# Performer features of queries and keys from plain float32 operands

## The chip, the cores and the metric

The kernel runs on one core of a Trainium2 chip. The metric is the device time of one execution, in microseconds. Before the change it is 1058.45 us, the median of 3 runs (1058.41 to 1059.62).

## The reference

The reference is one layer over 32 sequences (batches) of 256 tokens with 256 features in float32: a causal linear attention with random features (16 heads of 16, 64 features each) from the normed `x` to a context, added to `x`; then a block with a low-rank key and value projection, an attention across the 16 heads of each token, an output projection and 8 gated experts, added again. What the change touches is the making of the features:

```python
q, k = heads(layernorm(x)) * 256 ** -0.25, heads(ctx) * 256 ** -0.25
proj_q, proj_k = q @ random_features, k @ random_features        # 16 -> 64 per head
h_k = -0.5 * sum(k * k)                                          # the half norm of a key
q_kernel = exp(proj_q)
k_kernel = exp(h_k - max(h_k) + proj_k)
out = causal_scan(q_kernel + 1e-4, k_kernel + 1e-4, v)           # numerators / denominators
```

## The kernel before

Each engine has its program written out by hand. A batch `b` is one sequence; its work is cut into named steps (`fkp_(b)`, `fk_(b)`, `fq_(b)`, `X00_(b)`, ...), and each engine's list gives the order in which the steps of several batches follow each other. Batches 0 to 5 are listed singly; from there `slot(n)`, one per engine, is repeated and holds steps of some six batches at different stages. Steps signal each other by semaphores: `up(step, b)` counts, `at(step, b)` is waited for. Only the waits that the orders don't already imply are written.

The way of the features: VectorE turns the keys (`c_t_`, line 1543) and the normed queries (`x_t_`, line 1825) into `c_raw` and `x_raw`, 128 partitions by 512, in which each band of 32 partitions holds the two heads of a pair. ScalarE copies them to the rounded type (`k_hi_` 978, `q_hi_` 1124), GpSimd subtracts to get the low parts (`k_lo_` 495, `q_lo_` 573). The half norms of the keys, two per pair, are rounded by ScalarE (`h_hi_`), their low part is made by VectorE (`h_lo_`, 1798), both are turned (`h_tr_`, 1597) and copied (`h_t_`, 1033). The weights are `random_features` twice per band, scaled, also with a low part (`f_hi`, `f_lo`).

TensorE then multiplies in the rounded type (float32r): `feature_products` (2469) makes three rounds, high by high, low weight by high, high by low, each of four matmuls of 32 rows by 128 columns with 512 streamed columns, one per row tile and PSUM bank. For the keys a fourth round, `norm_products` (2477), adds the half norms over the same banks. ScalarE takes the exponentials from the banks (`ek0_` to `ek3_`, `eq0_` to `eq3_`), GpSimd adds the small constant (`pk0_` to `pk3_`, `pq0_` to `pq3_`), and the scores of the next slot use them: `scores` (2487, 2492) in plain float32 on tiles of 64 by 64, then `attend` (2499) in plain float32 on tiles of 128 by 32. The expert, projection and head products (2454 to 2456, 2517, 2518) are in the rounded type with three passes each.

TensorE's slot is: mm13, mm10, kv1, o, mm11, mm12, X00, X01, X11, X10, av0, av1, s, mm00, mm01, hn_t, mm02, av2, fkp, fk, av3, pv, h2_t, mm03, nt_t, dn, qq, fq, mm0g, o_tr, mm1g, kv0. `fkp_` waits for a z sum of an older batch (`b01`), `fq_` for `q_lo` and `o_x`. VectorE adds the experts' products to `z` (1528). PSUM banks are shared by hand (`BANK`); a bank of the features is later that of a transpose or of a product.

Of the kernel before, what the change touches and what calls it, by code (L numbers as in the profile page):

```python
# [5 lines left out]
F32 = mybir.dt.float32  # L6
F32R = mybir.dt.float32r
# [4 lines left out]
P = 128  # L12
# [4 lines left out]
M = 64  # L17
# [62 lines left out]
def build(nc, x_d, ctx_d, gx_d, gf_d, rf_d, g1_d, wq_d, bq_d, wdn_d, bdn_d, wup_d, bup_d,  # L80
          wo_d, bo_d, g2_d, wg_d, bg_d, we_d, out_d):
    ctx = ExitStack()
    with ctx:
# [21 lines left out]
        f_hi, f_lo, w_h = sb("f_hi", [P, P], F32R), sb("f_lo", [P, P], F32R), sb("w_h", [P, P], F32R)  # L105
# [29 lines left out]
        with ExitStack() as early:  # L135
            stage_q, stage_o = sb_early("stage_q", [P, C, D]), sb_early("stage_o", [P, C, D])
            stage_d = sb_early("stage_d", [P, C, 2 * R])
            stage_u, stage_b = sb_early("stage_u", [P, 2 * D]), sb_early("stage_b", [P, 2 * D])
            stage_f = sb_early("stage_f", [P, P])
# [27 lines left out]
        xn, x_raw, c_raw = sb("xn", [P, T, D]), sb("x_raw", [P, C * L]), sb("c_raw", [P, C * L])  # L167
        q_hi, q_lo = sb("q_hi", [P, C * L], F32R), sb("q_lo", [P, C * L], F32R)
        k_hi, k_lo = sb("k_hi", [P, C * L], F32R), sb("k_lo", [P, C * L], F32R)
        h2e, h_raw = sb("h2e", [P, T, PAIRS, 32]), sb("h_raw", [P, C * L])  # L170
        h_t = sb("h_t", [P, C * L], F32R)
# [4 lines left out]
        with ExitStack() as early:  # L176
# [18 lines left out]
            signal("once_pool0", "one_tri tri_low ident f_scale f_hi f_lo"),  # L195
            signal("pool0", "k_lo q_lo"),
            signal("pool1", "var_e rstd q_r v1"),
            signal("pool2", "pk1 m01 m10"),
            signal("pool3", "pq1 m00 m11"),
            signal("pool4", "pq0"),  # L200
            signal("pool5", "pq2"),
            signal("pool6", "pq3"),
            signal("pool7", "pk3"),
            signal("pool8", "x1 var_f r_f g_r"),
            signal("pool9", "d_v v_bd"),
            signal("pool10", "o_n z_y z0"),
            signal("pool11", "yb ms_e r2"),
            signal("pool12", "share gate"),
# [3 lines left out]
            signal("act1", "h_t ek0"),  # L212
            signal("act2", "k_hi"),
            signal("act3", "xn q_hi eq0"),
            signal("act4", "ek3 eq1 x001 x100"),
            signal("act5", "ek2 eq2 x000 x110"),
            signal("act6", "ek1 x011 nt0"),
            signal("act7", "eq3 x010 x111 nt1"),
            signal("act8", "x101"),
            signal("act9", "hn ht_hi d_hi q_bd"),  # L220
            signal("act10", "y p_bd ot_hi"),
            signal("act11", "k_bd"),
            signal("act12", "sq h2n h2_hi gexp"),
            signal("once_dve0", "zero_f first_least first_most first less_first clear least_ least stabilizer kept less wo_hi wdn_hi"),
            signal("keys_dve0", "key_sums"),
            signal("dve0", "h_lo h_tr"),
            signal("dve1", "c_t"),
            signal("dve2", "q_st q_bn x_t"),
            signal("dve3", "y01 y10 den_s den_d den o_x"),
            signal("dve4", "y00 y11"),  # L230
            signal("dve5", "g_st g_bn ht_lo"),
            signal("dve6", "d_lo q_t v_t p_t o_tok"),
            signal("dve7", "bqq smax ssub s_rec"),
            signal("dve8", "bkv0 k_t ot_lo"),
            signal("dve9", "bkv1"),
            signal("dve10", "y2 h2_lo"),
            signal("dve11", "ga gm grec a0g a11 b11 a12"),
            signal("dve12", "a1g a10 b10 b12 a13"),
            signal("dve13", "a00 b00 a01 b01 a02 b02 a03"),
            signal("once_pe0", "first_turned first_all most_turned stab_all"),  # L240
            signal("pe0", "fkp fk fq X00 X10"),
# [165 lines left out]
        def _(pool):  # L407
# [83 lines left out]

            @per_batch
# [77 lines left out]
            @per_batch  # L570
            def q_lo_(b):
                pool.wait_ge(*at("q_hi", b))
                pool.tensor_tensor(q_lo[:, :], x_raw[:, :], q_hi[:, :].bitcast(F32), ALU.subtract).then_inc(*up("q_lo", b))  # L573

            @per_batch
# [15 lines left out]
            def pk3_(b):  # L591
                if b in (2, 3, 4):
                    pool.wait_ge(*at("ek3", b))
# [30 lines left out]
            def feature_loads_():  # L624
                pool.wait_ge(*at("zero_f"))
                for n in range(8):
                    pool.dma_start(stage_f[HD * n:HD * (n + 1), M * (n % 2):M * (n % 2 + 1)], rf_d).then_inc(*rf_in.up(0))

            def f_scale_():
                pool.wait_ge(*rf_in.at(0))  # L630
                pool.tensor_scalar(stage_f[:, :], stage_f[:, :], QK_SCALE, 1.0, ALU.mult, ALU.mult).then_inc(*up("f_scale"))

            def f_hi_():
                pool.wait_ge(*at("f_scale"))
                pool.tensor_copy(f_hi[:, :], stage_f[:, :]).then_inc(*up("f_hi"))

            def f_lo_():
                pool.wait_ge(*at("f_hi"))
                pool.tensor_tensor(f_lo[:, :], stage_f[:, :], f_hi[:, :].bitcast(F32), ALU.subtract).then_inc(*up("f_lo"))
# [8 lines left out]
            def slot(n):  # L648
                gate_(n - 1)
                k_lo_(n + 4)  # L650
# [12 lines left out]
                q_lo_(n + 4)  # L663
# [16 lines left out]
            k_lo_(0)  # L680
            q_r_(0)
            f_scale_()
            f_hi_()
            q_lo_(0)
            f_lo_()
# [11 lines left out]
            k_lo_(1)  # L697
# [4 lines left out]
            q_lo_(1)  # L702
# [10 lines left out]
            k_lo_(2)  # L713
# [7 lines left out]
            q_lo_(2)  # L721
# [11 lines left out]
            k_lo_(3)  # L733
# [8 lines left out]
            q_lo_(3)  # L742
# [7 lines left out]
            k_lo_(4)  # L750
# [18 lines left out]
            q_lo_(4)  # L769
# [10 lines left out]
            k_lo_(5)  # L780
# [9 lines left out]
            q_lo_(5)  # L790
# [7 lines left out]
            k_lo_(6)  # L798
# [23 lines left out]
            q_lo_(6)  # L822
# [13 lines left out]
            k_lo_(7)  # L836
# [6 lines left out]
            q_lo_(7)  # L843
# [10 lines left out]
            k_lo_(8)  # L854
# [9 lines left out]
            q_lo_(8)  # L864
# [15 lines left out]
            k_lo_(9)  # L880
# [9 lines left out]
            q_lo_(9)  # L890
# [19 lines left out]
        def _(act):  # L910
# [40 lines left out]
            def h_hi_(b):  # L951
# [6 lines left out]
                act.activation(h2e[:, :, :, 0:2].bitcast(F32R), half_norms(b), ACT.Copy).then_inc(*up("h_hi", b))  # L958
# [12 lines left out]

            @per_batch
# [56 lines left out]

            @per_batch  # L1030
            def h_t_(b):
                act.wait_ge(*at("h_tr", b))
                act.activation(h_t[:, :], h_raw[:, :], ACT.Copy).then_inc(*up("h_t", b))
# [2148 lines left out]
```

## Time and profile before

| | us |
|---|---|
| median of the runs | 1058.45 |
| the profiled execution | 1063.04 |
| its span in the trace | 1061.3 |
| TensorE busy | 984.1 |
| VectorE busy | 885.9 |
| GpSimd busy | 793.3 |
| ScalarE busy | 763.1 |

The profile is one execution. PE is TensorE, PEld its weight loads (which overlap PE), DVE VectorE, ACT ScalarE, POOL GpSimd.
### The profile page before, as it was taken

What the parts mean: (1) busy time and instruction counts of PE and PEld (TensorE: products, weight loads), DVE (VectorE), ACT (ScalarE), POOL (GpSimd) and SP (SyncE); (2) the same over time, 40 slices, a digit from 0 to 9 for tenths busy, and PEclk for the clock granted to TensorE, in tenths of its full rate; (3) what the DMA queues carried; (4) which work ended last, traced back from release to release, by engine and by line L of the source; (5) the groups of instructions that cost most, each with busy time, mean ns of one, the idle gap of its engine ahead of it and who ended that gap; (6) DMA issues with size and microseconds to landing.
All of it is one profiled execution on the core that took longest, in us unless ns stands there. A gap on an engine that the chain in (4) does not pass through costs nothing.

```text
span 1061.3 us, 35315 instructions
## 1 busy us (share of the span) xinstructions
PE 984.1 (93%) x14918; PEld 824.8 (78%) x14918; DVE 885.9 (83%) x1860; ACT 763.1 (72%) x1628; POOL 793.3 (75%) x1275
## 2 busy tenths in 40 slices
PE   0467899999999999999999999999999999999998
PEld 0346678888878888888888888888888888888787
DVE  6777888888988888889888888888888889887887
ACT  5669876678777777877767777776777877776541
POOL 4478887777878778778787877778778777887551
PEclk9989999999999999999999999999999999999999
DMA  9600001100111100101110000011100101100000
GB/s 294 188 22 22 29 15 32 32 12 22 32 32 32 32 21 23 32 22 32 32 32 32 13 31 24 30 32 32 32 29 15 32 22 32 32 22 12 12 12 31
DMA packets 39439, 38.89 MB, mean 37 GB/s; under 512 B 3953, under 2 KB 39025, under 8 KB 39281
## 3 DMA queue, kind: packets, MB, share of 16 engines
q1 hardware_dynamic: 38896, 36.59, 11.0%
q8 instruction: 118, 1.93, 0.8%
q0 software_dynamic: 384, 0.04, 0.1%
q14 instruction: 41, 0.33, 0.1%
HBM read 28.23 MB, written 8.39 MB: 35 GB/s over the span
## 4 chain that ended last, share of the span: by engine, by line
PE 65%; POOL 14%; DVE 9%; ACT 4%; DMA 4%; issue 3%; SPq 1%; POOLq 0%; ACTq 0%
PE ps L2454 12%; PE ps L2456 11%; PE ps L2455 11%; PE ps L2499 7%; PE ps L2487 6%; PE ps L2469 4%; PE ps L2448 4%; PE ps L2533 3%; DMA c_in<-in_ctx 3%; PE ps L2509 2%; PE ps L2524 2%; DVE z L1528 2%; PE ps L2492 2%; DVE hk L1866 1%; POOL x L466 1%
## 5 line engine op out<-in xcount | busy, mean ns | idle before, releaser
L1528 DVE SCALAR_TENSOR_TENSOR z<-ps,gate,z 128x256 f32<-128x256 f32 x512 | 239.6, 473 | 28.6 <-POOL gate L550 16.2
L2454 PE MATMUL ps<-we_hi,h_hi 128*128 128x512 f32 (+2 forms) x640 | 237.9, 372 | 0.3 <-DVE qkv L1645 0.3
L2456 PE MATMUL ps<-we_hi,h_lo 128*128 128x512 f32 (+2 forms) x640 | 224.4, 351 | 0.0
L2455 PE MATMUL ps<-we_lo,h_hi 128*128 128x512 f32 (+2 forms) x640 | 224.1, 350 | 0.0
L2487 PE MATMUL ps<-qf,kf 64*64 64x192 f32 (+1 forms) x2048 | 152.2, 365 | 16.9 <-POOL kf L581 4.0
L2454 PEld LDWEIGHTS ps<-we_hi,h_hi 128*128 128x128 f32 x640 | 120.4, 188 | 26.5 <-issue 10.5
L2456 PEld LDWEIGHTS ps<-we_hi,h_lo 128*128 128x128 f32 x640 | 120.3, 188 | 17.3
L2455 PEld LDWEIGHTS ps<-we_lo,h_hi 128*128 128x128 f32 x640 | 120.8, 189 | 11.7
L2492 PEld LDWEIGHTS ps<-qf,kf 64*64 64x64 f32 x2048 | 106.3, 136 | 6.4
L2499 PE MATMUL ps<-att,v 128*32 128x256 f32 (+1 forms) x2048 | 103.4, 332 | 2.1 <-POOL att L521 1.2
L2492 PE MATMUL ps<-qf,kf 64*64 64x128 f32 (+1 forms) x2048 | 100.9, 247 | 0.0
L2499 PEld LDWEIGHTS ps<-att,v 128*32 128x32 f32 x2048 | 56.0, 110 | 48.7 <-issue 14.0
L473 POOL TENSOR_SCALAR v_bd<-v_t,sel_blk 128x512 f32<-128x512 f32 x128 | 88.5, 712 | 2.4
L2487 PEld LDWEIGHTS ps<-qf,kf 64*64 64x64 f32 x2048 | 63.2, 136 | 32.3 <-issue 15.4
L1006 ACT ACTIVATE k_bd<-k_t,sel_blk 128x512 f32<-128x512 f32 x128 | 81.7, 718 | 3.6 <-DVE k_t L1694 3.6
L989 ACT ACTIVATE att<-ps 128x512 f32<-128x512 f32 x32 | 19.2, 601 | 56.2 <-PE ps L2492 56.2
L1014 ACT ACTIVATE y<-x,shift_f,r_f 128x256 f32<-128x256 f32 x64 | 35.0, 595 | 33.7 <-DVE y L1652 33.7
L566 POOL TENSOR_SCALAR kf<-kf 128x512 f32<-128x512 f32 x31 | 19.3, 624 | 53.0 <-ACT kf L1108 52.5
L573 POOL TENSOR_TENSOR q_lo<-x_raw,q_hi 128x512 fp32r<-128x512 f32 x32 | 41.3, 1290 | 18.6 <-ACT q_hi L1124 18.3
L587 POOL TENSOR_TENSOR o_n<-o_tok,s_rec 128x512 f32<-128x512 f32 x32 | 41.7, 1304 | 14.2 <-DVE s_rec L1835 14.0
L1053 ACT ACTIVATE p_bd<-s_sub,off_tok 128x512 f32<-128x512 f32 x64 | 42.9, 725 | 11.8 <-DVE s_sub L1760 11.8
L947 ACT ACTIVATE gx<-ga,gm 128x8 f32<-128x8 f32 x64 | 18.7, 293 | 43.0 <-DVE gm L1618 43.0
(231 smaller groups left out, 3042.6 us busy)
## 6 DMA issues: line engine op xcount, KB each, us to landing
x_in<-in_x SPq DMA_DIRECT2D x32, 256.0 KB, 2.8
c_in<-in_ctx SPq DMA_DIRECT2D x64, 128.0 KB, 3.0
out<-z SPq DMA_DIRECT2D x32, 256.0 KB, 2.2
c_chunk<-in_ctx SPq DMA_DIRECT2D x14, 512.0 KB, 5.6
stage<-in_L_ffn_We SPq DMA_DIRECT2D x2, 1024.0 KB, 11.6
c_chunk<-in_ctx SPq DMA_DIRECT2D x2, 256.0 KB, 3.8
stage_o<-in_L_ffn_Wo SPq DMA_DIRECT2D x1, 256.0 KB, 3.5
stage_q<-in_L_ffn_Wq SPq DMA_DIRECT2D x1, 256.0 KB, 12.7
```

Of the source, the lines that this page charges most:

```text
L473: last = pool.tensor_scalar(v_bd[:, :, a, 0:HD], v_t[:, :, :], sel_blk[:, a:a + 1], 1.0, ALU.mult, ALU.mult)
L1006: last = act.activation(k_bd[:, :, a, :], k_t[:, :, :], ACT.Copy, scale=sel_blk[:, a:a + 1])
L1053: last = act.activation(p_bd[:, :, t, :], s_sub[:, :, :], ACT.Exp, scale=float(HD) ** -0.5, bias=off_tok[:, t:t + 1])
L1528: return dve.scalar_tensor_tensor(out=z[b % 2][:, t, :], in0=ps[:, bank, offset:offset + D], scalar=gate[:, t, ex:ex + 1], in1=z[b % 2][:, ...
L2448: last = pe.transpose(out[:, c * L + t * P:c * L + (t + 1) * P], src[:, t, c * P:(c + 1) * P], ident[:, :])
L2454: pe.matmul(out, a_hi(c), b_hi(c), start=(c == 0), stop=False)
L2455: pe.matmul(out, a_hi(c), b_lo(c), start=False, stop=False)
L2456: last = pe.matmul(out, a_lo(c), b_hi(c), start=False, stop=(c == C - 1))
L2469: last = pe.matmul(ps[:, BANK[f"f{of}{j}"], :], weight[own, :], src[own, :], start=(n == 0), stop=(n == 2 and not more), tile_position=(32 ...
L2487: pe.matmul(ps[M * c:M * c + M, own_banks[half], j * L + k:(j + 1) * L], kf[r, pr, k:k + M], qf[r, pr, k:L], start=True, stop=True, tile_p ...
L2492: last = pe.matmul(ps[M * c:M * c + M, last_banks[half], q + k:q + P], kf[r, pr, P + M * c:P + M * c + M], qf[r, pr, P + k:L], start=True, ...
L2499: last = pe.matmul(ps[32 * j:32 * j + 32, bank, half * L + part * P:half * L + L], v1[:, part, 8 * oct + 2 * j + half, :], att[:, half, j, ...
```

## The change

The features of q and k and the norms become one product each, in plain float32, straight from the turned operands. The rounded copies (`k_hi_`, `q_hi_`, `h_t_`), the low parts (`k_lo_`, `q_lo_`, `h_lo_`, `f_hi_`, `f_lo_`) and their semaphores go. `x_raw`, `c_raw` and `h_raw` get two buffers each. The order of all other steps stays; a few waits that the removed steps implied are written out (`v1_` for batches 0, 8 and 9, `pk3_` for batch 5). The diff, without the lists in which only calls of the removed steps are dropped:

```diff
-        f_hi, f_lo, w_h = sb("f_hi", [P, P], F32R), sb("f_lo", [P, P], F32R), sb("w_h", [P, P], F32R)
+        w_f, w_h = sb("w_f", [P, P]), sb("w_h", [P, P])
...
-        q_hi, q_lo = sb("q_hi", [P, C * L], F32R), sb("q_lo", [P, C * L], F32R)
-        k_hi, k_lo = sb("k_hi", [P, C * L], F32R), sb("k_lo", [P, C * L], F32R)
+        x_raw = [sb(f"x_raw{n}", [P, C * L]) for n in range(2)]
+        c_raw = [sb(f"c_raw{n}", [P, C * L]) for n in range(2)]
+        h_raw = [sb(f"h_raw{n}", [P, C * L]) for n in range(2)]
...
             def v1_(b):
-                if b == 4:
+                if b in (4, 8):
                     pool.wait_ge(*at("av2", b - 1))
-                if b == 5:
+                if b in (5, 9):
                     pool.wait_ge(*at("av3", b - 1))
+                if not b:
+                    pool.wait_ge(*at("zero_v1"))
...
-            def k_lo_(b):
-                pool.wait_ge(*at("k_hi", b))
-                pool.tensor_tensor(k_lo[:, :], c_raw[:, :], k_hi[:, :].bitcast(F32), ALU.subtract).then_inc(*up("k_lo", b))
...
             def pk3_(b):
-                if b in (2, 3, 4):
+                if 2 <= b <= 5:
                     pool.wait_ge(*at("ek3", b))
...
-            def k_hi_(b):
-                if b in (0, 2, 4):
-                    act.wait_ge(*at("c_t", b))
-                if b == 1:
-                    act.wait_ge(*at("fkp", b - 1))
-                act.activation(k_hi[:, :], c_raw[:, :], ACT.Copy).then_inc(*up("k_hi", b))
...
-            def h_lo_(b):
-                if b in (0, 1, 2):
-                    dve.wait_ge(*at("h_hi", b))
-                dve.tensor_tensor(h2e[:, :, :, 2:4], half_norms(b), h2e[:, :, :, 0:2], ALU.subtract).then_inc(*up("h_lo", b))
...
-            def feature_products(of, hi, lo, more=False):
-                for n, (weight, src) in enumerate([(f_hi, hi), (f_lo, hi), (f_hi, lo)]):
-                    for j in range(4):
-                        own = slice(32 * j, 32 * j + 32)
-                        last = pe.matmul(ps[:, BANK[f"f{of}{j}"], :], weight[own, :], src[own, :],
-                                         start=(n == 0), stop=(n == 2 and not more), tile_position=(32 * j, 0),
-                                         skip_group_check=more)
-                return last
+            def feature_products(of, src, more=False):
+                for j in range(4):
+                    own = slice(32 * j, 32 * j + 32)
+                    last = pe.matmul(ps[:, BANK[f"f{of}{j}"], :], w_f[own, :], src[own, :], start=True, stop=not more,
+                                     tile_position=(32 * j, 0), skip_group_check=more)
+                return last
...
-                    last = pe.matmul(ps[:, BANK[f"fk{j}"], :], w_h[own, :], h_t[own, :],
+                    last = pe.matmul(ps[:, BANK[f"fk{j}"], :], w_h[own, :], h_raw[b % 2][own, :],
                                      start=False, stop=True, tile_position=(32 * j, 0), skip_group_check=True)
...
             def fq_(b):
-                pe.wait_ge(*at("q_lo", b))
...
-                feature_products("q", q_hi, q_lo).then_inc(*up("fq", b))
+                feature_products("q", x_raw[b % 2]).then_inc(*up("fq", b))
...
             def fk_(b):
                 if not b:
-                    pe.wait_ge(*at("h_t", b))
-                norm_products().then_inc(*up("fk", b))
+                    pe.wait_ge(*at("h_tr", b))
+                norm_products(b).then_inc(*up("fk", b))
```

## Rows read from the trace of the kernel before

**Rows 1.** The page: busy time, share of the span, instructions of each engine.

```profile
PE 984.1 (93%) x14918; PEld 824.8 (78%) x14918; DVE 885.9 (83%) x1860; ACT 763.1 (72%) x1628; POOL 793.3 (75%) x1275
```

**Rows 2.** By stretches: length, then PE, PEld, DVE, ACT, POOL busy, clock, DMA.

```profile
60.00:120.00 60.00, 44.28 (x783) 35.78 (x780) 47.38 (x89) 46.06 (x93) 51.02 (x77) 0.91 0.07 22
120.00:200.00 80.00, 75.69 (x1221) 62.76 (x1214) 64.42 (x138) 60.30 (x128) 62.41 (x102) 1.00 0.08 23
300.00:400.00 100.00, 98.05 (x1602) 82.60 (x1604) 85.24 (x184) 74.77 (x160) 79.12 (x127) 1.00 0.10 31
```

**Rows 3.** Groups by line, TensorE, 300 to 940 us: busy, mean ns, idle before.

```profile
L2487 PE MATMUL ps<-qf,kf 64*64 64x256 f32 (+1 forms) x1344 | 96.4, 356 | 3.6 <-ACT att L984 1.0 <-DVE z L1528 0.7
...
L2469 PE MATMUL ps<-k_hi,f_hi 32*128 32x512 f32 x84 | 10.6, 495 | 2.6 <-DVE z L1528 2.5
```

**Rows 4.** TensorE in order of time: start us, length us, group; q and k features.

```profile
504.37 0.50 PE L2469 MATMUL ps<-q_hi,f_hi 32*128 32x512 f32 x4
504.71 0.40 PE L2469 MATMUL ps<-q_hi,f_lo 32*128 32x512 f32 x4
504.95 0.40 PE L2469 MATMUL ps<-q_lo,f_hi 32*128 32x512 f32 x4
505.28 0.39 PE L2454 MATMUL ps<-we_hi,h_hi 128*128 128x264 f32 x1
...
527.56 0.51 PE L2469 MATMUL ps<-k_hi,f_hi 32*128 32x512 f32 x4
...
528.70 0.86 PE L2499 MATMUL ps<-att,v 128*32 128x256 f32 x16
```

**Rows 5.** Groups by line and form, whole span: the steps that the change removes.

```profile
L495 POOL TENSOR_TENSOR k_lo<-c_raw,k_hi 128x512 fp32r<-128x512 f32 x32 | 41.4, 1294 | 5.4 <-ACT k_hi L978 3.4
L573 POOL TENSOR_TENSOR q_lo<-x_raw,q_hi 128x512 fp32r<-128x512 f32 x32 | 41.3, 1290 | 18.6 <-ACT q_hi L1124 18.3
...
L1124 ACT ACTIVATE q_hi<-x_raw 128x512 fp32r<-128x512 f32 x32 | 20.7, 648 | 2.1 <-DVE x_raw L1825 2.1
...
L978 ACT ACTIVATE k_hi<-c_raw 128x512 fp32r<-128x512 f32 x32 | 19.9, 622 | 0.0
...
L1798 DVE TENSOR_TENSOR h2e<-hk_less,h2e 128x32 f32<-128x32 f32 x31 | 7.5, 243 | 0.0
```

**Rows 6.** The same view, TensorE: float32 score products of 256 columns.

```profile
L2487 PE MATMUL ps<-qf,kf 64*64 64x256 f32 x1024 | 152.2, 393 | 16.9 <-POOL kf L581 4.0 <-POOL qf L431 2.5 <-ACT att L984 2.5
```

**Rows 7.** TensorE in order of time: blocks of scores, and two attends.

```profile
515.31 0.60 PE L2487 MATMUL ps<-qf,kf 64*64 64x256 f32 x8
...
515.86 0.60 PE L2487 MATMUL ps<-qf,kf 64*64 64x256 f32 x8
...
519.60 1.51 PE L2499 MATMUL ps<-att,v 128*32 128x256 f32 x32
520.92 1.08 PE L2524 MATMUL ps<-k_bd,q_bd 128*32 128x64 f32 x64
```

**Rows 8.** One line: weight loads, ns min/median/max, first and last start us.

```profile
L2469 PEld LDWEIGHTS ps<-k_hi,f_lo x128: 181/184/333, 25.4 to 956.2; 32*128 32x128 f32 x128
```

**Rows 9.** The chain that ended last, 0 to 135 us: start us, us.

```profile
57.73 1.41 POOL q_lo L573
...
79.66 0.76 PE ps L2477 x4
...
111.37 1.30 POOL k_lo L495
```

**Rows 10.** TensorE in order of time, in the ramp.

```profile
30.89 0.66 PE L2469 MATMUL ps<-q_hi,f_lo 32*128 32x512 f32 x4
31.32 0.66 PE L2469 MATMUL ps<-q_lo,f_hi 32*128 32x512 f32 x4
...
114.68 0.65 PE L2487 MATMUL ps<-qf,kf 64*64 64x256 f32 x8 [1.19 <-POOL qf L412]
...
124.87 0.50 PE L2469 MATMUL ps<-k_hi,f_hi 32*128 32x512 f32 x4 [0.90 <-DVE s_sub L1760]
```

More of the change, by code:

```diff
@@ L194, in build @@
         signals = [
[L195 to L208, printed above, removed]
+            signal("once_pool0", "one_tri tri_low ident f_scale"),
+            signal("pool0", "var_e rstd q_r v1"),
+            signal("pool1", "pk1 m01 m10"),
+            signal("pool2", "pq1 m00 m11"),
+            signal("pool3", "pq0"),
+            signal("pool4", "pq2"),
+            signal("pool5", "pq3"),
+            signal("pool6", "pk3"),
+            signal("pool7", "x1 var_f r_f g_r"),
+            signal("pool8", "d_v v_bd"),
+            signal("pool9", "o_n z_y z0"),
+            signal("pool10", "yb ms_e r2"),
+            signal("pool11", "share gate"),
             signal("keys_act0", "square"),
@@ L232, in build @@
[L232 to L239, printed above, removed]
+            signal("act1", "xn ek1 eq2"),
+            signal("act2", "ek0 x001 x100"),
+            signal("act3", "ek3 eq0 x000 x110"),
@@ new lines, in build @@
+            signal("act4", "ek2 eq1 x011 nt0"),
+            signal("act5", "eq3 x010 x111 nt1"),
+            signal("act6", "x101"),
+            signal("act7", "hn ht_hi d_hi q_bd"),
+            signal("act8", "y p_bd ot_hi"),
+            signal("act9", "k_bd"),
+            signal("act10", "sq h2n h2_hi gexp"),
+            signal("once_dve0", "zero_f first_least zero_v1 first_most first less_first clear least_ least stabilizer kept less wo_hi wdn_hi"),
+            signal("keys_dve0", "key_sums"),
@@ new lines, in build @@
+            signal("dve0", "h_tr"),
+            signal("dve1", "q_st q_bn"),
+            signal("dve2", "y01 y10 den_s den_d den o_x"),
+            signal("dve3", "y00 y11"),
+            signal("dve4", "g_st g_bn ht_lo"),
+            signal("dve5", "d_lo q_t v_t p_t o_tok"),
+            signal("dve6", "bqq smax ssub s_rec"),
+            signal("dve7", "bkv0 k_t ot_lo"),
+            signal("dve8", "bkv1"),
+            signal("dve9", "y2 h2_lo"),
+            signal("dve10", "ga gm grec a0g a11 b11 a12"),
@@ L240, in build @@
+            signal("dve11", "a1g a10 b10 b12 a13"),
+            signal("dve12", "a00 b00 a01 b01 a02 b02 a03"),
             signal("once_pe0", "first_turned first_all most_turned stab_all"),
[L241 removed]
+            signal("pe0", "fk fq X00 X10"),
             signal("pe1", "X01 av0 av2 nt_t"),
@@ L1540, in c_t_ @@
                 dve.wait_ge(*c_load.at(b))
-                if b in (1, 8, 10):
-                    dve.wait_ge(*at("k_lo", b - 1))
-                dve.transpose(blocks(c_raw), c_in[b % 2][:, :, :].rearrange("p t (a d) -> p (t a) d", d=32)).then_inc(*up("c_t", b))
+                dve.transpose(blocks(c_raw[b % 2]), c_in[b % 2][:, :, :].rearrange("p t (a d) -> p (t a) d", d=32))
             @per_batch
@@ L1592, in h_tr_ @@
             def h_tr_(b):
-                if b in (0, 1, 2):
-                    dve.wait_ge(*at("h_lo", b))
-                if b in (2, 4):
-                    dve.wait_ge(*at("h_t", b - 1))
-                dve.transpose(blocks(h_raw), h2e[:, :, :, :].rearrange("p t a k -> p (t a) k")).then_inc(*up("h_tr", b))
+                if b in (1, 2):
+                    dve.wait_ge(*at("h_hi", b))
+                dve.transpose(blocks(h_raw[b % 2]), h2e[:, :, :, :].rearrange("p t a k -> p (t a) k")).then_inc(*up("h_tr", b))
             @per_batch
@@ L1824, in x_t_ @@
                     dve.wait_ge(*at("xn", b))
-                dve.transpose(blocks(x_raw), xn[:, :, :].rearrange("p t (a d) -> p (t a) d", d=32)).then_inc(*up("x_t", b))
+                dve.transpose(blocks(x_raw[b % 2]), xn[:, :, :].rearrange("p t (a d) -> p (t a) d", d=32))
             @per_batch
@@ L1837, in zero_f_ @@
             def zero_f_():
-                dve.memset(stage_f[:, :], 0.0).then_inc(*up("zero_f"))
+                dve.memset(w_f[:, :], 0.0).then_inc(*up("zero_f"))
             def zero_v1_():
-                dve.memset(v1[:, :, :, :], 0.0)
+                dve.memset(v1[:, :, :, :], 0.0).then_inc(*up("zero_v1"))
             def sel_h_():
@@ L2802, in fkp_ @@
                     pe.wait_ge(*at("y11", b - 1))
-                feature_products("k", k_hi, k_lo, more=True).then_inc(*up("fkp", b))
+                feature_products("k", c_raw[b % 2], more=True)
             @per_batch
```

122 lines of the change are left out of this document (7 added, 115 removed).

## The prediction

> **What bounds the kernel now.** I read the profile from the outside in. The busy times first: TensorE 984 us, or 93% of the span, ahead of VectorE with 83% [rows 1]. Then the same by stretches, since a share over the whole span hides where it is lost: from 300 to 400 us TensorE is busy 98 of 100 us, from 120 to 200 us 75.7 of 80, and from 60 to 120 us only 44.3 of 60, where GpSimd with 51.0 is the busiest engine [rows 2]. So there are two regimes: a ramp until about 125 us, in which chains through the other engines decide, and then a steady part in which TensorE has no room. How little room is seen from its idle time: between 300 and 940 us, 21 batches of some 30.4 us, it waited 3.6 us ahead of the scores and 2.6 us ahead of the k features [rows 3], together 0.30 us a batch. None of it stands ahead of the q features, and what stands ahead of the k features is a wait for VectorE's z sums, not for the copies that the change removes.
>
> Inside a batch the features take a known place. The k group with its norms goes from 527.56 to 528.70, so 1.14 us for four rounds of four matmuls; the q group from 504.37 to 505.28, 0.91 us for three rounds [rows 4]. The four matmuls of a round sit on four row tiles and run together: round to round is 0.24 us (504.71 to 504.95), for 512 columns. I take 0.235, since 1.14 less 0.91 is 0.23. The rest of each group, 1.14 - 4 x 0.235 = 0.20 us, is lead-in and change of tiling, which the change keeps.
>
> **The change part by part.**
>
> *Removed on the other engines, per batch:* GpSimd's two subtractions, 1.290 + 1.294 = 2.58 us; ScalarE's three copies of 0.622 to 0.648, 1.90 us; VectorE's low part of the norms, 0.243 us [rows 5]. In the steady part none of the three engines sets the end, so I cost all of this at nothing there; what hides it is TensorE's own 98%. If that cover were gone, the most to win would be the 0.30 us of stall.
>
> *Removed on TensorE:* two of three rounds for q and k each. *Added:* what remains, and the norms, now reads plain float32 operands. A float32 matmul appears in this kernel as two records a product: the 256-column score products are 16 a batch, yet 1024 records stand there for 32 batches [rows 6]. Their price comes from two places [rows 7]. A block of score products (each half of the array's columns takes 256 + 64 or 192 + 128 = 320 columns) goes from 515.31 to 515.86: 0.55 us, or 1.72 ns a column. Two attends on four column tiles, 2 x (256 + 128) = 768 columns, go from 519.60 to 520.92: 1.32 us, again 1.72 ns. The present round costs 0.235 / 512 = 0.46 ns. So float32 is 3.7 times dearer per column, and the tiles still run together. No row shows float32 on four row tiles of 32; the bounds are four array cycles at 2.4 GHz, 512 x 4 / 2.4 = 0.853 us, and 512 x 1.72 = 0.88 us. I take 0.87, between them, as the 1.72 holds the lead-ins of short blocks.
>
> - q features: 0.87 instead of 3 x 0.235 = 0.705: +0.165 us (bounds +0.15 and +0.175).
> - k features and norms: 2 x 0.87 = 1.74 instead of 4 x 0.235 = 0.94: +0.80 us (bounds +0.77 and +0.82). The norms make most of this: one round becomes a float32 round.
>
> *A rule against it.* The weights of the second round are loaded while the first still streams: a load takes 184 ns at the median [rows 8], and yet the rounds follow at 0.24 us, of which 512 / 2.4 = 213 ns is streaming. The Trainium skill, "TensorE: Matmul & The Clock Gate", Part 3, The mechanism, says that a weight load overlaps a matmul in flight only when its row group differs. By that each round would show its load; the trace does not agree here, and the sum by the rule is the third rival below.
>
> *Which batches pay.* The k group of batch 4 starts at 124.9 us [rows 10], where the ramp ends; batches 5 to 31 pay for k, 27 x 0.80 = 21.6 us, and batches 4 to 31 for q, 28 x 0.165 = 4.6 us. Together +26.2 us (bounds 24.8 and 27.6). Nothing follows from later waits: who waits for the features (the exponentials, then the transposes that reuse their banks) stands behind them in TensorE's own order at an unchanged distance, and ScalarE reaches the exponentials earlier, having three copies less.
>
> *The ramp.* Four of the removed subtractions lie on the chain that ended last, the first at 57.73 with 1.41 us, the last at 111.37 with 1.30 [rows 9]; with the two of 1.27 and 1.28 between, 5.3 us. They don't all come back. In batch 1 the exponentials of q set the next GpSimd step, and these wait for TensorE, so I keep 0.4 of 1.41. In batch 2 the norms are themselves on the chain (79.66, 0.76 us for one round): longer by 0.6 to 1.3, plus some 0.2 for q, which eats the 1.27. In batches 3 and 4 two of them, 2.6 us, stand ahead of the scores at 114.68; but TensorE is itself idle only 1.19 us before these [rows 10], so 1.2 comes back. At the very start a round takes 0.43 us (30.89 to 31.32) [rows 10]: the norms of batch 0 grow by 4 x 0.43 - 0.43 = 1.3 less the copy of 0.6 ahead of them, the q group by 0.4, and as VectorE's sums of the keys wait for ScalarE behind these exponentials, I take 0.8 as lost. With 0.4 + 0 + 1.2 - 0.8 the ramp gives about -1 us (bounds -6, where every subtraction counts, and +3, where only the longer rounds do).
>
> *The early steady part.* From 120 to 200 us TensorE is idle 4.3 us, 2.7 more than the rate of 300 to 400 us would give, and GpSimd is then 78% busy [rows 2]. With 2.58 us less a batch there I take half of the excess, -1.4 us (bounds 0 and -2.7).
>
> *Waits added:* v1(0) for a memset that is long done, v1(8), v1(9) for attends of the batch before, ek3(5) for pk3(5): GpSimd's queue stands behind them, with 2.58 us of new slack a batch. Nothing.
>
> Sum: 26.2 - 1 - 1.4 = +23.8 us. The profiled execution took 1063.0 us around its span of 1061.3, the median is 1058.45; the difference is not in the terms, so I add to the median: 1082.
>
> **The rivals.**
>
> 1. *Absorbed.* The longer groups take the place of the stalls (0.30 us a batch, 27 batches: 8 us) and the whole ramp gain of 6 arrives: 26.2 - 8 - 6 = +12, 1071. For it: GpSimd is 79% busy in the steady part. Against: the stalls wait for VectorE's sums and ScalarE's score copies, right behind TensorE's own work; neither chain holds a removed step.
> 2. *Faster: a product at two cycles a column.* If the second record cost nothing, a round would be 0.44 us: q 0.44 - 0.705 = -0.265, k 0.88 - 0.94 = -0.06, over 27.5 batches -9 us, with the -2.4 of ramp and early part: 1047. It decides at a round below 0.55 us, where the seven rounds of today, 1.645 us, equal three new ones. Against it stand both pairs of [rows 7]; for it, that neither is a 32-row tile. The Trainium skill, "Perfetto Trace Analysis", Engine Utilization, halves the output rate for FP32_LOW_HIGH, which is this price if it holds for a whole product; its page "FP8 and Floating Point Precision", TensorE Precision Notes, has true FP32 as four passes, and with that the rows agree.
> 3. *Loads show.* If each further round showed its load, 0.10 (the lead-in of the first, 0.34 against 0.24 [rows 4]) to 0.18 us [rows 8], four times a batch: +11 to +20 more, 1093 to 1102. Against: today's rounds hide it in a shorter stream.
> 4. *Tiles in turn.* If the two records of a tile had to follow each other before the next tile starts, a set of four would take five half rounds, 2.18, and the k group nine, 3.9: +4.4 us a batch, 1180. Against: score tiles start together.
>
> **How the numbers follow.** Forecast 1082, chance 0.78, with its own range 1073 to 1091 from the bounds above (24.8 - 6 - 3 to 27.6 + 3, and a little for what chains I misread); rival 1 0.09, rival 2 0.05, rival 3 0.05, rival 4 0.03. To hold 8 in 10 the range takes in rival 1 and the lower end of rival 3: 1069 to 1094. About 0.2% is what a measurement of this kernel can tell from no change. Faster: rival 2, 0.05. Within: 0.02, taken from rival 1 with a larger relief. Slower: 0.93.
>
> **What would show it.** Right: two records a product on the feature lines; k group about 1.9 us and q group about 1.1; some 31.3 us a batch with TensorE 98% busy; GpSimd near 69% of the steady part, ScalarE near 66%. Scores of batch 3 start up to 1.5 us earlier or later than 114.7. Wrong: a round of 0.44 us (rival 2), rounds spaced over 0.95 (3), four starts a round apart (4), or idle ahead of the scores gone (1).

## The result and the profile after

The changed kernel takes 1080.05 us (median of 4 runs, 1079.07 to 1080.41), the kernel before on the same chip 1059.03 us (4 runs, 1058.41 to 1060.05). The medians are 21 us apart. The ratio of the runs is 1.0179, with an interval of 1.0161 to 1.0197, which makes it 19 us (17 to 21) of the 1059; where parts are added up below, differences are taken from ratios throughout. The prediction said 1082, within 1069 to 1094.

The profiled execution of the changed kernel took 1079.07 us with a span of 1077.0; that of before lay 4.6 us above its median. The two spans therefore differ by only 15.7 us, and whatever is read off the two traces side by side must add up to that.

The page of the kernel after, busy times (columns as in [rows 1]):

```profile
PE 1011.0 (94%) x14790; PEld 816.2 (76%) x14790; DVE 878.5 (82%) x1828; ACT 716.0 (66%) x1532; POOL 710.1 (66%) x1209
```

Against [rows 1], GpSimd lost 83 us and ScalarE 47 of busy time, and TensorE gained 27. The kernel's time went the way of TensorE's.

The three stretches of [rows 2], after (length, then PE, PEld, DVE, ACT, POOL busy, clock, DMA):

```profile
60.00:120.00 60.00, 47.07 (x888) 36.63 (x888) 48.34 (x94) 45.42 (x91) 46.12 (x78) 0.97 0.10 28
120.00:200.00 80.00, 77.17 (x1107) 61.51 (x1108) 62.09 (x132) 54.17 (x119) 54.62 (x91) 1.00 0.08 24
300.00:400.00 100.00, 99.48 (x1583) 81.25 (x1579) 84.33 (x181) 70.35 (x152) 69.66 (x120) 1.00 0.10 31
```

In the steady part (last line) TensorE went from 98.05 to 99.48 of 100 us while GpSimd fell to 69.7 and ScalarE to 70.4 (the prediction had 69 and 66). In the ramp (first line) GpSimd is no longer the busiest engine: 46.1 us instead of 51.0, and TensorE was busy 2.8 us longer.

The feature groups of TensorE in order of time, after (start us, length us, group). These answer [rows 4]:

```profile
500.60 1.14 PE L2354 MATMUL ps<-c_raw,w_f 32*128 32x512 f32 x8
501.56 1.04 PE L2361 MATMUL ps<-h_raw,w_h 32*128 32x512 f32 x8
502.53 0.86 PE L2383 MATMUL ps<-att,v 128*32 128x256 f32 x16
...
508.55 1.14 PE L2354 MATMUL ps<-x_raw,w_f 32*128 32x512 f32 x8
509.62 0.39 PE L2340 MATMUL ps<-we_hi,h_hi 128*128 128x264 f32 x1
```

Four products now stand as eight records. The k group with its norms goes from 500.60 to 502.53, 1.93 us; it was 1.14. The q group goes from 508.55 to 509.62, 1.07 us; it was 0.91. With the 0.20 us of lead-in and change of tiling that the prediction kept, a set of four float32 products is (1.93 - 0.20) / 2 = 0.865 us. The prediction took 0.87.

Groups by line and form, TensorE, whole span, after (count, busy, mean ns, idle before and what ended it):

```profile
L2354 PE MATMUL ps<-c_raw,w_f 32*128 32x512 f32 x256 | 37.4, 655 | 10.8 <-DVE ps L1747 6.6 <-ACT nt L982 1.2 <-ACT att L969 1.2
L2354 PE MATMUL ps<-x_raw,w_f 32*128 32x512 f32 x256 | 37.4, 655 | 3.9 <-DVE o_x L1467 1.3 <-DVE o_tok L1726 1.0 <-ACT nt L1044 0.9
L2361 PE MATMUL ps<-h_raw,w_h 32*128 32x512 f32 x256 | 34.4, 606 | 0.7 <-DVE h_raw L1499 0.7
```

Each line has 256 records: 32 batches, four tiles, two records a product.

**Where the 15.7 us of the two traces lie.** One group of k features per batch makes a ruler. Before, batch 4 starts its group at 124.87 [rows 10], batches 8 and 31 here (before, in order of time):

```profile
252.64 0.51 PE L2469 MATMUL ps<-k_hi,f_hi 32*128 32x512 f32 x4
...
956.06 0.51 PE L2469 MATMUL ps<-k_hi,f_hi 32*128 32x512 f32 x4
```

After, batches 4, 8 and 31:

```profile
120.88 1.14 PE L2354 MATMUL ps<-c_raw,w_f 32*128 32x512 f32 x8 [0.90 <-DVE s_sub L1662]
...
249.46 1.14 PE L2354 MATMUL ps<-c_raw,w_f 32*128 32x512 f32 x8
...
970.83 1.14 PE L2354 MATMUL ps<-c_raw,w_f 32*128 32x512 f32 x8
```

By the lengths of its groups the kernel after pays 0.79 + 0.16 = 0.95 us more a batch once TensorE is the limit. What the difference of the traces falls short of that is given back:

| stretch | before | after | difference | cost at 0.95 a batch | given back |
|---|---|---|---|---|---|
| start to batch 4 | 124.87 | 120.88 | -4.0 | not counted | 4.0 |
| batch 4 to 8 | 127.77 | 128.58 | +0.8 | 3.8 | 3.0 |
| batch 8 to 31 | 703.42 | 721.37 | +18.0 | 21.9 | 3.9 |
| batch 31 to the end | 105.2 | 106.2 | +1.0 | 0.95 | 0 |

Some 0.5 us of the first line is not the change's doing: ScalarE's first step waits for the input to land, until 7.56 us before and until 7.05 after.

```profile
7.56 1.28 ACT L1139 ACT_TABLE_LOAD   x1 [7.56 <-DMA c_in<-in_ctx]
```

```profile
7.05 1.28 ACT L1076 ACT_TABLE_LOAD   x1 [7.05 <-DMA c_in<-in_ctx]
```

The forecast gave -1 to the first line, -1.4 to the second and nothing to the third. In the third the trace shows what went. TensorE's idle time by line, 300 to 940 us, after (the same view as [rows 3]):

```profile
L2371 PE MATMUL ps<-qf,kf 64*64 64x256 f32 (+1 forms) x1336 | 95.8, 356 | 2.7
...
L2354 PE MATMUL ps<-c_raw,w_f 32*128 32x512 f32 x164 | 23.5, 641 | 0.0
```

The 2.6 us ahead of the k features in [rows 3], a wait for VectorE's z sums, are gone, and the 3.6 ahead of the scores are 2.7: together 3.5 of the 3.9. (Batches without a stall are 30.37 us apart before and 31.28 after. By these 0.91 the price, and with it the 3.9, is a little smaller.)

### The profile page after: what moved, and what is told of

Its sections match the earlier page's. It is cut to its first block, busy times and chain, and to the rows that moved or that the text cites. A ratio compares the mean times of both kernels' runs of the same rounds, so it can differ in the third digit from the quotient of the medians.

```text
span 1077.0 us, 34834 instructions
## 1 busy us (share of the span) xinstructions
PE 1011.0 (94%) x14790; PEld 816.2 (76%) x14790; DVE 878.5 (82%) x1828; ACT 716.0 (66%) x1532; POOL 710.1 (66%) x1209
## 4 chain that ended last, share of the span: by engine, by line
PE 84%; DVE 5%; ACT 5%; POOL 4%; issue 1%; DMA 1%; SPq 0%; POOLq 0%; DVEq 0%; ACTq 0%
PE ps L2340 15%; PE ps L2341 14%; PE ps L2342 14%; PE ps L2383 8%; PE ps L2371 8%; PE ps L2354 6%; PE ps L2334 4%; PE ps L2417 3%; PE ps L2361 3%; PE ps L2408 2%; PE ps L2393 2%; PE ps L2376 2%; ACT att L936 1%; DVE hk L1762 1%; ACT att L931 1%; PE ps L2402 1%
## 5 line engine op out<-in xcount | busy, mean ns | idle before, releaser
L1726 DVE STREAM_TRANSPOSE o_tok<-ps 128x544 f32<-128x544 f32 x32 | 24.0, 749 | 43.5 <-PE ps L2417 43.4
L879 ACT ACTIVATE qf<-ps 128x512 f32<-128x512 f32 x32 | 19.2, 599 | 53.7 <-PE ps L2354 53.7
L421 POOL CAST down_v<-down 128x256 fp32r<-128x256 f32 x32 | 21.6, 675 | 50.3 <-DVE down L1492 50.2
```

## The experiments

The kernel before ran beside each set on the same chip, with medians of 1061.1 (first four), 1061.05 (next four) and 1061.42 us (last two). All ratios are against these; the change itself was measured beside its own 1059.03 alone.

**1. The cost alone.** All copies and low parts are still made and waited for, by the same engines in the same order; only TensorE's operands are the plain ones. The turned operands have two buffers, as in the change. (`...` marks what is left out of a diff.)

```diff
-            def feature_products(of, hi, lo, more=False):
-                for n, (weight, src) in enumerate([(f_hi, hi), (f_lo, hi), (f_hi, lo)]):
...
+            def feature_products(of, src, more=False):
...
+                    last = pe.matmul(ps[:, BANK[f"f{of}{j}"], :], stage_f[own, :], src[own, :], start=True, stop=not more,
+                                     tile_position=(32 * j, 0), skip_group_check=more)
...
-                    last = pe.matmul(ps[:, BANK[f"fk{j}"], :], w_h[own, :], h_t[own, :],
+                    last = pe.matmul(ps[:, BANK[f"fk{j}"], :], w_h[own, :], h_raw[b % 2][own, :],
```

> All copies and low parts stay on the other engines as before, only TensorE's feature and norm products read the turned operands in plain float32 (the copies are made and not used). Theory (TensorE pays 0.93 us a batch from batch 4 on, and the freed engines give back 5 to 8 us, mostly in the ramp): the cost without the relief, 1059 + 27 x 0.93 + 2 for the longer rounds in the ramp, about 1086, so 5 to 8 over the changed kernel. Rival (nothing comes back, the freed engines were hidden everywhere): 1080, as the changed kernel.

Measured: 1087.0 us (1085.31 to 1089.16), ratio 1.0237 (1.0219 to 1.0254), so +25.1 us (23.2 to 27.0; the medians differ by 25.9). The sum of the prediction for TensorE's part was +26.2. The cost was sized right, and it is some 6 us more than the whole change costs.

**2. The relief alone.** The other engines work as after the change. TensorE keeps three rounds in the rounded type for q and k and one for the norms, on a constant tile; the features are therefore not those of the inputs.

```diff
+                for n in range(3):
                     for j in range(4):
...
+                        last = pe.matmul(ps[:, BANK[f"f{of}{j}"], :], w_r[own, :], held[own, :],
+                                         start=(n == 0), stop=(n == 2 and not more), tile_position=(32 * j, 0),
+                                         skip_group_check=more)
```

> The other engines as in the changed kernel, without copies and low parts; TensorE makes the three rounds and the one norm round of before in the rounded type, on a tile held constant (so the features are not those of the reference; left out is that they depend on the inputs). Theory: 1059 less 5 to 8, about 1052, with a batch of 30.35 us. Rival (hidden everywhere): 1059, and the whole difference of the change is 21 of cost.

Measured: 1053.33 us (1052.52 to 1056.39), ratio 0.993 (0.9912 to 0.9948): -7.4 us (5.5 to 9.3). With the first run this adds up to +17.7, and the whole change was measured at +19 (17 to 21): as far as can be told the two parts simply add. The forecast had -2.4 for this part.

**3. Norms as before.** q and k features in plain float32, the norms still rounded, with low part, copy and one round.

```diff
+                rounds = [(f_hi, hi), (f_lo, hi), (f_hi, lo)] if plain is None else [(stage_f, plain)]
...
                     last = pe.matmul(ps[:, BANK[f"fk{j}"], :], w_h[own, :], h_t[own, :],
```

> Features of q and k in plain float32 as in the change, but the half norms rounded, split and copied as before, one round in the rounded type. Theory (price by rounds: a float32 set takes 0.86 us, a rounded one 0.235): the norms are 0.62 of the 0.93 us a batch, so 27 x 0.62 = 17 us come back, less 1 for the copy in the ramp: 1064. Rival (the price is the change between types or tilings, not the stream): norms and features then share it by groups, and less than 9 us come back: 1071 or more.

Measured: 1064.79 us (1063.54 to 1067.32, 7 runs), ratio 1.0036 (1.0024 to 1.0048). So +3.8 us net for q and k, and some 15 of the 19 us come from the norms, where one rounded round was replaced by a float32 set (0.865 instead of 0.235). The rival, by which less than 9 us would have come back (1071 or more), is out.

**4. Plain float32 only in the first five batches.** As run 3, but from batch 5 on the three rounds and the copies are back.

```diff
+                if b < PLAIN:
+                    return
                 pool.wait_ge(*at("k_hi", b - PLAIN))
                 pool.tensor_tensor(k_lo[:, :], c_raw[b % 2][:, :], k_hi[:, :].bitcast(F32), ALU.subtract)
```

> Norms as before; features in plain float32, without copies and low parts, in batches 0 to 4 alone, from batch 5 on the three rounds of before. Theory (the relief counts in the ramp, the cost in the steady part): the ramp gain of about 4 us, less one batch of 0.15 + 0.15: 1055. Rival (nothing comes back): 1059 to 1061.

Measured: 1057.38 us (1054.96 to 1058.9), ratio 0.9961 (0.9947 to 0.9975): 4 us faster than before. It keeps what the ramp gives and doesn't pay later.

**5 to 7. Which engine's relief is it?** The change as it is, with GpSimd's two subtractions a batch put back on a constant tile, free of waits and unread (run 5); the same for ScalarE's three copies (run 6); and the cost alone with the q features no longer waiting for their low part, the turned operands coming free when GpSimd has read them (run 7).

```diff
+            def k_lo_(b):
+                pool.tensor_tensor(dead["k_lo"][:, :], held[:, :], held[:, :], ALU.subtract)
...
+            def k_hi_(b):
+                act.activation(dead["k_hi"][:, :], held[:, :], ACT.Copy)
...
             def fq_(b):
-                pe.wait_ge(*at("q_lo", b))
```

> The changed kernel, with GpSimd given back its two 128x512 subtractions per batch at the places where they stood, but on a constant tile: they wait for nothing, and nobody waits for them, so only GpSimd's time is given back. The earlier runs leave about 7 us between the cost alone (1087.0) and the whole change (1080.05). Theory: it is GpSimd's 2.58 us per batch in the ramp, where GpSimd is the busiest engine; then this kernel takes back most of it, 1084 to 1087, with the first scores of batch 3 at about 115 instead of 110.7 us, and waits of some tenths ahead of the k features are back in some steady batches. Rival: it is the chain copy, subtraction, features that got shorter, not GpSimd's time; then this stays at 1080 to 1082 and batch 3 at 111 to 112 us. Rival: ScalarE; also 1080 to 1081.

> The changed kernel, with ScalarE given back its three 128x512 copies per batch at the places where they stood, on a constant tile, without waits and read by nobody. Theory (GpSimd carries the relief): 1080 to 1081.5, batch 3's first scores within 1 us of 110.7. Rival (ScalarE carries it): 1084 to 1087, batch 3 at about 115 us.

> The kernel of the cost alone, 1087.0 (all copies and low parts still made, with their waits; TensorE in plain float32), with one thing less: TensorE's q features no longer wait for the low part, and the turned operands come free when GpSimd has read them. Theory (GpSimd's time): 1085.5 to 1087.5, batch 3's first scores near 115.5 us as in the cost alone. Rival (the chain through copy and subtraction): 1080 to 1082.5, batch 3 near 111 us. Between 1083 and 1085 would say that the two share it.

Measured: 1081.65 us (1079.79 to 1082.07), 1080.41 us (1078.88 to 1081.35) and 1086.53 us (1085.78 to 1087.01). The ratios are 1.0188, 1.0181 and 1.0236. My theory that GpSimd's time alone carries the 7 us between the medians fell by run 5, though run 7 came out where it said: put back alone, GpSimd's time takes 1.0 us by the ratios (1.6 by the medians). ScalarE's takes 0.2, and letting TensorE off the q wait gains 0.1; all three are within the intervals. None was enough.

**8. Plain float32 in the first eight batches.** As run 4 with `PLAIN = 8`.

> As the kernel with plain float32 features in batches 0 to 4 alone (1057.4), but in batches 0 to 7; norms as before throughout. Three more batches pay twice 0.86 - 0.705 = 0.155 us, 0.9 us in all, and get back what GpSimd's and ScalarE's relief is worth between 150 and 250 us. Theory (the relief is worth its price only until TensorE is full, by about 200 us): 1056.5 to 1058.5, no measurable gain over the five. Rival (the relief is worth more later too): below 1055.5.

Measured: 1057.03 us (1054.94 to 1057.72), ratio 0.9957 (0.9941 to 0.9972). No gain over run 4 that can be told, as expected: the 0.4 us between the two lie far inside their intervals, so in batches 5 to 7 the price and the relief of the q and k features differ by less than some 2.5 us. That they cancel is not shown.

**9 and 10. The loads together, and the waits between them.** Run 9 has runs 5 and 6 in one, on a smaller constant tile. In run 10 all copies and low parts of q and k are made as before, and the norms' copy too; GpSimd waits for ScalarE and ScalarE for VectorE, but no product waits for a copy. The norms go to their product without low part, which VectorE no longer makes, and the first k products don't wait for the weights' low part.

```diff
-                    pe.wait_ge(*at("h_t", b))
+                    pe.wait_ge(*at("h_tr", b))
...
-                    pe.wait_ge(*at("f_lo"))
+                    pe.wait_ge(*at("f_scale"))
```

> The changed kernel with both loads given back at once: GpSimd's two subtractions and ScalarE's three copies per batch, on a small constant tile, with no waits and no readers. One by one they gave back 1.6 and 0.4 us of the 7. Theory now (the 7 us are mostly not engine time, but steps that stand in order behind each other's waits): the two add up, 1081.5 to 1083. Rival (the loads only bind together, since GpSimd can hide behind ScalarE and the other way round): 1085 to 1087.

> The kernel of the cost alone with everything off TensorE's path: copies and low parts are still made, with the waits of GpSimd for ScalarE and of ScalarE for VectorE, but no product of TensorE waits for them; the half norms go straight to their product without low part and copy, and the first k products do not wait for the weights' low part. Against the run in which only the q features were freed (1086.5) this frees the norms and the first products; against the run with both loads and no waits it adds the waits inside GpSimd's and ScalarE's queues. Theory (queues held up by waits): 1084 to 1086.5. Rival (the norms' chain low part, turn, copy, and the start): 1081 to 1083. In between: both.

Measured: 1082.03 us (1080.06 to 1084.02) and 1084.49 us (1083.59 to 1084.85). The ratios are 1.0195 (1.0181 to 1.021) and 1.0215 (1.0201 to 1.0229). The loads add up and no more. From the cost alone down to the change the ladder is:

| kernel | us | ratio to before | step, us | median over its own before, us |
|---|---|---|---|---|
| 1, the cost alone | 1087.0 | 1.0237 | | 25.9 |
| 7, q features without their wait | 1086.53 | 1.0236 | -0.1 | 25.5 |
| 10, norms and first products freed too | 1084.49 | 1.0215 | -2.2 | 23.1 |
| 9, loads on a constant tile, without waits | 1082.03 | 1.0195 | -2.1 | 20.6 |
| the change, no load either | 1080.05 | 1.0179 | -1.7 | 21.0 |

By the ratios the relief is split about evenly over three steps. A step of 2 us is about as large as half an interval of a ratio (1.5 to 2 us), so the sizes are rough, and one step could still carry more than half. The last step, engine time, can't be told from nothing: by the medians it is +0.4.

How far the ramp has come in each kernel shows at the first scores of batch 3, TensorE, in order of time. Before they start at 114.68, released by GpSimd's qf [rows 10]. The cost alone:

```profile
115.48 0.65 PE L2488 MATMUL ps<-qf,kf 64*64 64x256 f32 x8 [1.22 <-POOL qf L415]
```

Run 10, no product waits for a copy:

```profile
115.51 0.65 PE L2491 MATMUL ps<-qf,kf 64*64 64x256 f32 x8 [1.21 <-POOL qf L415]
```

Run 9, the loads without waits:

```profile
113.28 0.65 PE L2451 MATMUL ps<-qf,kf 64*64 64x256 f32 x8 [0.91 <-POOL qf L419]
```

Run 5, GpSimd's load alone:

```profile
112.37 0.65 PE L2406 MATMUL ps<-qf,kf 64*64 64x256 f32 x8 [0.92 <-POOL qf L419]
```

Run 6, ScalarE's load alone:

```profile
111.36 0.65 PE L2419 MATMUL ps<-qf,kf 64*64 64x256 f32 x8 [0.91 <-DVE y L1601]
```

And the change itself:

```profile
110.68 0.65 PE L2371 MATMUL ps<-qf,kf 64*64 64x256 f32 x8 [0.91 <-DVE y L1554]
```

Wherever GpSimd has its subtractions, GpSimd's addition to qf is what the scores wait for; without them it is VectorE's sum of an older batch's output projection (y2, line 1554), one to three us earlier. That is what is late next. Run 7 is the latest, with the input landing 1.2 us later than in the cost alone (VectorE's first sum of keys starts at 10.97 us, there at 9.79):

```profile
117.31 0.65 PE L2493 MATMUL ps<-qf,kf 64*64 64x256 f32 x8 [1.19 <-POOL qf L415]
```

Run 10 is as late as the cost alone though nothing on TensorE waits for a copy. Its GpSimd stands in order behind two waits for ScalarE. GpSimd's waits in run 10, 0 to 125 us (what waited, released by what: us in total, times, longest; line 579 is the subtraction of q, which there writes into the tile of k):

```profile
POOL k_lo L579 <- ACT q_hi L1130: 6.3, 1, 6.3
...
POOL gamma L649 <- DVE hk L1872: 3.3, 1, 3.3
POOL k_lo L500 <- ACT k_hi L984: 3.3, 1, 3.3
```

And in run 9:

```profile
POOL gamma L634 <- DVE hk L1842: 9.2, 1, 9.2
```

The two waits, 9.6 us, are not themselves what sets run 10 back. Both end by 22.02 us, and in run 9, which hasn't got them, GpSimd waits longer for VectorE: 9.2 us instead of 3.3 here, and 6.5 instead of 3.5 ahead of the statistics of `x`, together 8.9. Of the 2.2 us by which run 10 is behind at these scores, 1.4 are there at the first k group, which waits for VectorE in both. Run 10, then run 9:

```profile
25.15 2.09 PE L2474 MATMUL ps<-c_raw,stage_f 32*128 32x512 f32 x8 [7.50 <-DVE ps L1857]
```

```profile
23.78 2.09 PE L2434 MATMUL ps<-c_raw,w_f 32*128 32x512 f32 x8 [6.64 <-DVE ps L1827]
```

What VectorE loses there is told below, under the start. The other 0.9 us can be GpSimd's load itself, for a subtraction of the constant tile takes 1.04 us instead of 1.29, and seven stand between these points, 1.7 us less in all:

```profile
L409 POOL TENSOR_TENSOR dead_k_lo<-held 128x512 fp32r<-128x512 f32 x32 | 33.4, 1043 | 0.2
```

So runs 5 and 9 put back four fifths of GpSimd's time, and in batch 0 at other moments; what a wait in a queue costs by itself isn't shown by any run.

## Why the prediction was right, and where a term was not

**TensorE's part: right, in size and mechanism.** Forecast +0.80 for k and +0.165 for q; the groups grew by 0.79 and 0.16. 27 x 0.79 + 28 x 0.16 = 25.8, and the run with this part alone measured 25.1 (23.2 to 27.0). The bounds (a round of 0.853 to 0.88) held the 0.865.

**The ramp: right sign, mis-sized, and gained at other places.** Forecast -1 (bounds -6 to +3); by the traces -4.0 at batch 4, which is in the bounds, 0.5 of it the input. The k groups of batches 0 to 3, before:

```profile
25.26 0.80 PE L2469 MATMUL ps<-k_hi,f_hi 32*128 32x512 f32 x4 [7.48 <-DVE ps L1851]
...
55.56 0.50 PE L2469 MATMUL ps<-k_hi,f_hi 32*128 32x512 f32 x4 [1.29 <-ACT nt L1040]
...
75.59 0.50 PE L2469 MATMUL ps<-k_hi,f_hi 32*128 32x512 f32 x4 [0.92 <-DVE att L1780]
...
100.25 0.50 PE L2469 MATMUL ps<-k_hi,f_hi 32*128 32x512 f32 x4 [1.06 <-ACT att L1022]
```

After:

```profile
23.33 2.09 PE L2354 MATMUL ps<-c_raw,w_f 32*128 32x512 f32 x8 [6.64 <-DVE ps L1747]
...
54.20 1.14 PE L2354 MATMUL ps<-c_raw,w_f 32*128 32x512 f32 x8 [1.21 <-ACT nt L982]
...
73.22 1.14 PE L2354 MATMUL ps<-c_raw,w_f 32*128 32x512 f32 x8 [0.92 <-DVE att L1682]
...
96.51 1.14 PE L2354 MATMUL ps<-c_raw,w_f 32*128 32x512 f32 x8 [1.18 <-ACT att L969]
```

| term | forecast gain, us | lead of the change by the traces, us | gain, us |
|---|---|---|---|
| start | -0.8 | 1.4 at batch 1 | +1.4, 0.5 of it the input |
| batch 1 | 0.4 | 2.4 at batch 2 | +1.0 |
| batch 2 | 0 | 3.7 at batch 3 | +1.4 |
| batches 3 and 4 | 1.2 | 4.0 at the scores of batch 3 | +0.3 |

The failing terms are the start, put down as a loss, and batch 2, put at nothing; the last term was too large. I credited each removed step with what the chain that ended last let back, step by step, and charged the longer rounds against it; the chain names only the step that came last, and where it runs through VectorE's steps at the start, its rows don't tell that these are long beside a removed one. The scores of batch 3 start 4.0 us earlier than in [rows 10], outside the 1.5 us that the prediction allowed.

**The start: a loss that didn't come.** I took 0.8 us as lost in batch 0 for longer rounds. After, the k group of batch 0 starts at 23.33 us and the q group at 28.95, where the q group before had its second round at 30.89 [rows 10]. The first k group waits in both kernels for a step of VectorE that clears a PSUM bank (the brackets of the first line of each list above), not for a low part, and VectorE gets there 1.4 us sooner, counted from the landing of the input (25.26 - 7.56 = 17.70 us, and 23.33 - 7.05 = 16.28). Two of its steps make this up. VectorE and GpSimd before, in order of time:

```profile
11.17 1.21 DVE L1847 TENSOR_TENSOR sel_h<-ident 32x2 f32<-32x2 f32 x4
...
22.37 1.01 DVE L1885 TENSOR_SCALAR hk_first<-hk,first 128x32 f32<-128x32 f32 x1
```

```profile
10.60 1.27 POOL L495 TENSOR_TENSOR k_lo<-c_raw,k_hi 128x512 fp32r<-128x512 f32 x1 [3.43 <-ACT k_hi L978]
...
22.08 1.26 POOL L573 TENSOR_TENSOR q_lo<-x_raw,q_hi 128x512 fp32r<-128x512 f32 x1 [6.28 <-ACT q_hi L1124]
```

VectorE after:

```profile
10.66 0.64 DVE L1743 TENSOR_TENSOR sel_h<-ident 32x2 f32<-32x2 f32 x4
...
21.28 0.22 DVE L1781 TENSOR_SCALAR hk_first<-hk,first 128x32 f32<-128x32 f32 x1
```

They are long in every trace in which a GpSimd subtraction runs beside them (before, runs 1, 7 and 10: 1.21 to 1.22 and 1.01 to 1.08 us), and short in all others (0.64 and 0.22). So a removed step gave back time on another engine, which does not have to wait for it there; by what the subtraction holds VectorE up, no row shows. The norms' copy that lay ahead of TensorE adds some 0.7: the norms of batch 0 start at 28.73 us before and at 26.14 after.

**The early steady part: right where it was worked out.** Forecast -1.4 (bounds 0 and -2.7), from the idle time between 120 and 200 us. There TensorE was idle 4.3 us before and 2.8 after: 1.5 less. The 3.0 of the table are counted from batch 4 to batch 8, at some 250 us; the forecast left the part after 200 us out.

**The steady part: a gain that I costed at nothing.** The prediction said that the stalls of 0.30 us a batch belong to chains that hold no removed step and would stay (rival 1, absorbed). By the traces more than half of them went: 6.2 us in 640 became 2.7. The extra length of the groups taking their place is not all of it. In the cost alone, which has the same length, a wait ahead of the k features remains, TensorE's idle time by line, 300 to 940 us:

```profile
L2488 PE MATMUL ps<-qf,kf 64*64 64x256 f32 (+1 forms) x1320 | 94.7, 356 | 2.7
L2471 PE MATMUL ps<-c_raw,stage_f 32*128 32x512 f32 x160 | 22.8, 640 | 1.8 <-DVE z L1531 1.6
```

The 0.9 us ahead of the scores went with the longer groups (2.7 here too). In the relief alone, with the groups of before, it is the other way round: 3.9 ahead of the scores, and no wait ahead of the features.

```profile
L2380 PE MATMUL ps<-qf,kf 64*64 64x256 f32 (+1 forms) x1361 | 97.9, 356 | 3.9 <-ACT att L938 3.6 <-DVE z L1441 0.3
...
L2362 PE MATMUL ps<-held,w_r 32*128 32x512 f32 x504 | 40.7, 424 | 0.0
```

So the wait for z hangs on the removed steps, or on the waits for them, against what the prediction said of that chain. It is also gone or nearly so in runs 5, 6, 7, 9 and 10 (0.2 us at most), so neither GpSimd's time nor ScalarE's, nor both, bring it back; which step does stays open.

**The sum.** The two sides by experiment are +25.1 and -7.4, where I had +26.2 and -2.4; the measured change is +19 by the ratio and +21 by the medians, where I had +23.8. So the forecast of 1082 came within 2 us of 1080.05 with the relief sized at a third; that is in part luck, and by the ratio it was nearly 5 us too high. One bound was added up wrongly: with 0.82 and 0.175 the upper one for TensorE's part is 27.0, not 27.6; nothing hangs on it. By the traces, 4.0 + 3.0 + 3.9 = 10.9 us came back, more than the 7.4 of run 2. The landing of the input is 0.5 of that; the profiled execution of before, 4.6 us above its median, is large enough for the rest of the gap: it may have had stalls that the median hasn't. That is argued, not shown.

**The rivals.** Two cycles a column (1047) is out: that set would be 0.44 us and is 0.865. The set takes 0.865 us for 512 columns, 1.69 ns a column, at a granted clock of 1.00, which is 2.4 GHz: four array cycles. The Trainium skill, "FP8 and Floating Point Precision", TensorE Precision Notes, has true FP32 as four passes, and the trace agrees. Tiles in turn (1180) is out: it wanted 3.9 us for the k group, which takes 1.93. Loads that show (1093 to 1102) are out. The weight loads of the feature line, ns min/median/max:

```profile
L2354 PEld LDWEIGHTS ps<-c_raw,w_f x256: 181/184/333, 23.3 to 971.0; 32*128 32x128 f32 x128
```

Each record has its load of 184 ns, as in [rows 8], and yet the norms' set starts 0.96 us after the k set (500.60 to 501.56) and is over 0.97 later (502.53), with one lead-in or change of tiling in each. The loads of the norms' weights start 0.43 us ahead of their product, while the k set still streams on the same four row tiles (weight loads, in order of time):

```profile
501.13 0.20 PEld L2361 LDWEIGHTS ps<-h_raw,w_h 32*128 32x128 f32 x4 [0.22 <-issue]
```

By the rule weighed in the prediction, from the Trainium skill, "TensorE: Matmul & The Clock Gate", Part 3, The mechanism, that a load overlaps only a matmul of another row group, two loads a set would stand in that time; the 0.853 us of streaming and 2 x 0.184 would be 1.22, and the trace does not agree. The same section also names a load into a background weight buffer, which the prediction left out; the row would fit it. Absorbed (1071, +12) is out by the medians, but its mechanism was at work: of the 8 us of stalls and the 6 of the ramp that it wanted, the traces show 3.9 and 4.0. By the two traces alone, +15.7, it was nearer than the forecast.

## What to carry to other kernels

Float32 on TensorE costs 3.7 times the rounded type for the same columns, so three rounded rounds against one float32 product is nearly even (+0.16 us), while one rounded round that becomes float32 is what a kernel bound by TensorE pays for: look first at the product that took one round only. Where the other engines bound only the ramp, make the exchange only in the ramp's batches: run 4 is faster than both kernels. When a step is removed, look also at what the other engines did beside it: here 1.4 us of the ramp came from two VectorE steps that were long only beside a GpSimd subtraction; the chain of waits runs through both (0.63 us in the first of the four `sel_h`, 0.94 in `hk_first`), but doesn't tell why they are long. And when its load is put back on other data, compare its duration first (1.04 us instead of 1.29).

## What the runs showed that I had not expected

Clock and time did not go together in the ramp. From 60 to 120 us the granted clock of TensorE was 0.91 before [rows 2] and 0.97 after. The relief alone had the lowest, and is 7.4 us faster than before (run 2, same columns as the stretches above):

```profile
60.00:120.00 60.00, 47.72 (x892) 39.53 (x892) 46.09 (x91) 42.83 (x86) 44.77 (x75) 0.89 0.10 28
```

So a gain in the ramp does not need a higher clock. TensorE is idle for 12 of these 60 us there, so that a slower matmul can go into its idle time; that this is the reason is argued, not shown.
